# Graph attention and expert layer on one core: fewer, realigned edge visits, x handled ahead of the visit tables, and the first gathers ahead of the barrier

### What does this kernel compute?

```python
h = _layernorm(x)
ms = mean(h * h, axis=-1); h = h * rsqrt(ms + 1e-6) * rms_w
h = h @ W_down                                  # 1250 x 256
src = concat(src, loop); dst = concat(dst, loop)
xl = (h @ Wl).reshape(n, 4, 64)
xr = (h @ Wr).reshape(n, 4, 64)
msg = xl[src] + xr[dst]
act = where(msg > 0, msg, 0.2 * msg)
e = einsum('ehd,hd->eh', act, att)
m = segment_max(e, dst)
p = exp(e - m[dst])
denom = segment_sum(p, dst)
alpha = p / (denom[dst] + 1e-16)
out = segment_sum(alpha[..., None] * xl[src], dst)
x = x + out.reshape(n, 256) @ W_up
# then x = x + mlp(layernorm(x)) + product-key experts(layernorm(x)): not touched by the change
```

### What was edited?

- The list of edges is padded in front by 896 entries instead of 960, so the chunks are cut 64 edges away from where they were, and the real edges still fill 40 chunks; the visits number 40.
- VectorE handles the first group of x before it computes the table of visits, and the statistics of the other groups one group at a time. ScalarE, no longer VectorE, copies the projections out of PSUM.
- The first two gather buffers, the index buffers and xr3 move to memory that the projections leave free. GpSimd issues the 8 gathers of the first visit ahead of the barrier. SyncE waits for the store of xr after the barrier, just before the first load of xr rows.
- Sums and maxima of a node lie side by side in one row, in SBUF and in DRAM: the initial store of the state is one transfer instead of four, and the way back takes 5 transfers instead of 10.

```diff
@@ -83,8 +83,10 @@
 
         xs = sb("xs", [P, NT, D])
 
-        slot4 = sb("slot4", [P, (NT + 1) * HEADS * SLOT + KH * D])
-        acc_all = slot4[:, KH * D:].rearrange("p (t h s) -> p t h s", t=NT + 1, h=HEADS)
+        slot4 = sb("slot4", [P, (NT + 1) * 2 * ST + KH * D])
+        nodes = slot4[:, KH * D:].rearrange("p (t a s) -> p t a s", t=NT + 1, a=2)
+        acc_all = nodes[:, :, :, 0:HEADS // 2 * SLOT].rearrange("p t a (i s) -> p t a i s", s=SLOT)
+        m_all = nodes[:, :, :, HEADS // 2 * SLOT:ST]
         wup_s = slot4[:, 0:KH * D].rearrange("p (k n) -> p k n", k=KH)
         ident = sb("ident", [P, P])
         ident_b = sb("ident_b", [P, P], BF16)
...
@@ -164,13 +164,18 @@
         valid = carve(MAXV)
         visits_n = carve(MAXV)
 
+
+        late = at[0]
+        xr3 = carve((NT + 1) * 3 * HID, BF16).rearrange("p (t s n) -> p t s n", t=NT + 1, s=3)
+        gath = [carve(T * XW).rearrange("p (t n) -> p t n", t=T) for _ in range(2)]
+        idx = [carve(T, I32) for _ in range(U)]
+
         assert WS >= 4 * D
         xn = slot[1][:, 0:2 * D].rearrange("p (i d) -> p i d", i=2)
         xnt = slot[1][:, 2 * D:4 * D].rearrange("p (k c) -> p k c", k=KD)
         xr_rest = slot[0][:, 0:2 * HID].rearrange("p (t n) -> p t n", t=2)
 
         at[0] = g_at
-        gath = [carve(T * XW).rearrange("p (t n) -> p t n", t=T) for _ in range(2)]
         gath += [m[:, 0:T * XW].rearrange("p (t n) -> p t n", t=T) for m in slot[0:2]]
         wgt = carve(T * HEADS * SLOT).rearrange("p (t n) -> p t n", t=T)
         relu_t = carve(T * HID).rearrange("p (b n) -> p b n", b=2)
...
@@ -263,7 +268,7 @@
         Z_BANK = 5
         xl_dram = nc.dram_tensor("xl_rows", (NT * P, XW), F32, kind="Internal").ap()
         xr_dram = nc.dram_tensor("xr_rows", (ROWS, 3 * HID), BF16, kind="Internal").ap()
-        state_dram = nc.dram_tensor("state_rows", (2, ROWS, ST), F32, kind="Internal").ap()
+        state_dram = nc.dram_tensor("state_rows", (ROWS, 2, ST), F32, kind="Internal").ap()
         comp_dram = nc.dram_tensor("comp_rows", (NT, P, COMP), F32, kind="Internal").ap()
...
@@ -462,30 +468,35 @@
 
             sp.wait_ge(xl_ready, 1)
             sp.dma_start(xl_dram.rearrange("(t p) n -> p t n", p=P), xl).then_inc(xl_out, 16)
+            sp.wait_ge(tab_ready, 1)
+            sp.sem_inc(sp_turn, 1)
+            sp.dma_start(idx[0], src[:, bass.ds(chunk_of(sp, 0), T)]).then_inc(idx_in[0], 16)
             sp.wait_ge(xr_ready, 1)
             sp.dma_start(xr_dram.rearrange("(t p) n -> p t n", p=P), xr3.rearrange("p t s n -> p t (s n)")).then_inc(xr_out, 16)
-            sp.wait_ge(xr_out, 16)
             phase(sp, 1)
 
             def sp_edges(at):
                 v, u = at.v, at.u
                 c, b = chunk_of(sp, v), base_of(sp, v)
-                sp.wait_ge(idx_seen, v + 1)
-                sp.wait_ge(idx_free, v + 1)
-                sp.sem_inc(sp_turn, 1)
-                sp.dma_start(idx[u], src[:, bass.ds(c, T)]).then_inc(idx_in[u], 16)
+                if not isinstance(v, int) or v > 0:
+                    sp.wait_ge(idx_seen, v + 1)
+                    sp.wait_ge(idx_free, v + 1)
+                    sp.sem_inc(sp_turn, 1)
+                    sp.dma_start(idx[u], src[:, bass.ds(c, T)]).then_inc(idx_in[u], 16)
                 sp.wait_ge(drow_free, v + 1)
                 sp.sem_inc(sp_turn, 1)
                 sp.dma_start(drow, dst[bass.ds(c * P, CH)].rearrange("(o n) -> o n", o=1).broadcast_to((P, CH)))\
                     .then_inc(drow_in, 16)
                 sp.dma_start(dst_c[u], dst_cols[:, bass.ds(c, T)]).then_inc(drow_in, 16)
                 sp.wait_ge(xr_free, v + 1)
+                if isinstance(v, int) and v == 0:
+                    sp.wait_ge(xr_out, 16)
                 sp.sem_inc(sp_turn, 1)
                 sp.dma_start(xr_w[u][0:WN, :, :].rearrange("p s n -> p (s n)"), xr_dram[bass.ds(b, WN), 0:2 * HID]).then_inc(xr_in[u], 16)
                 sp.dma_start(xr_w[u][WN:P, 0, :], xr_dram[bass.ds(b, WN), 2 * HID:3 * HID]).then_inc(xr_in[u], 16)
 
             def rows_at(b):
-                return [state_dram[a, bass.ds(b, WN), :] for a in range(2)]
+                return [state_dram[bass.ds(b, WN), a, :] for a in range(2)]
 
             def load_state(b):
                 for a, rows in enumerate(rows_at(b)):
@@ -499,20 +510,17 @@
 
             def sp_front(at, after, then, far):
                 sp_edges(at)
-                for a in range(2):
-                    rows = state_dram[a, :, :].rearrange("(t p) s -> p t s", p=P)
-                    sp.dma_start(rows[:, :, 0:HH * SLOT], acc_all[:, :, a * HH:(a + 1) * HH, :].rearrange("p t h s -> p t (h s)")).then_inc(state_stored, 16)
-                    sp.dma_start(rows[:, :, HH * SLOT:ST], m_all[:, :, a * HH:(a + 1) * HH]).then_inc(state_stored, 16)
+                sp.dma_start(state_dram.rearrange("(t p) a s -> p t (a s)", p=P), nodes.rearrange("p t a s -> p t (a s)")).then_inc(state_stored, 16)
                 sp_edges(after)
                 sp_edges(then)
                 sp_edges(far)
-                sp.wait_ge(state_stored, 64)
+                sp.wait_ge(state_stored, 16)
 
...
                 b_out, b_in = base_of(sp, before.v - 1), base_of(sp, before.v)
                 store_state(before.v - 1, b_out)
-                sp.wait_ge(state_stored, 32 * before.v + 96)
...
-                for a in range(2):
-                    sp.dma_start(acc_all[:, 2 * g:2 * g + 2, a * HH:(a + 1) * HH, :].rearrange("p t h s -> p t (h s)"),
-                                 state_dram[a, 2 * g * P:(2 * g + 2) * P, 0:HH * SLOT].rearrange("(t p) n -> p t n", p=P)).then_inc(acc_back[g], 16)
+                sp.dma_start(nodes[:, 2 * g:2 * g + 2, :, :].rearrange("p t a s -> p t (a s)"),
+                             state_dram[2 * g * P:(2 * g + 2) * P, :, :].rearrange("(t p) a s -> p t (a s)", p=P)).then_inc(acc_back[g], 16)
             sp.dma_start(wq_s, wq_t.rearrange("(k p) n -> p k n", p=P)).then_inc(fw2_in, 16)
             sp.dma_start(wg_s, wg_t.rearrange("(k p) n -> p k n", p=P)).then_inc(fw2_in, 16)
...
@@ -585,19 +592,21 @@
             pool.wait_ge(const_ready, 8)
             pool.wait_ge(xl_out, 16)
             pool.sem_inc(idx_seen, U)
-            phase(pool, 1)
 
             def pool_front(at):
                 v, n, u = at.v, at.n, at.u
                 pool.wait_ge(idx_in[u], 16 * n + 16)
-                pool.wait_ge(wg_ready[0], v + 1)
-                pool.wait_ge(wg_ready[1], v + 1)
+                if not isinstance(v, int) or v > 0:
+                    pool.wait_ge(wg_ready[0], v + 1)
+                    pool.wait_ge(wg_ready[1], v + 1)
                 pool.tensor_tensor(pace_pool[:, u:u + 1], zero_pool[:], zero_pool[:], ALU.add).then_inc(idx_seen, 1)
                 for t in range(T):
                     pool.indirect_dma_start(gath[u][:, t, :], None, xl_dram[:, :],
                                             bass.IndirectOffsetOnAxis(ap=idx[u][:, t:t + 1], axis=0)).then_inc(g_in[u][t // HT], 16)
 
-            run_visits(pool, lambda at, after, then, far: pool_front(at), lambda at, before, after, then, far: pool_front(at), lambda at: None)
+            pool_front(Visit(0, 0, 0))
+            phase(pool, 1)
+            run_visits(pool, lambda at, after, then, far: None, lambda at, before, after, then, far: pool_front(at), lambda at: None)
             phase(pool, 2)
             phase(pool, 3)
...
@@ -631,17 +640,37 @@
         def _(act):
             act.sem_inc(xnt_ready, 1)
 
-            for n, t in enumerate((slice(0, 2), slice(2, NT))):
-                act.wait_ge(var_ready, 2 * n + 1)
+            def act_deviations(g):
+                t = slice(2 * g, 2 * g + 2)
+                act.wait_ge(var_ready, 2 * g + 1)
                 act.activation(nrm[:, 1, t], nrm[:, 0, t], ACT.Sqrt).then_inc(sd_ready, 1)
-                act.wait_ge(var_ready, 2 * n + 2)
+                act.wait_ge(var_ready, 2 * g + 2)
                 act.activation(nrm[:, 3, t], nrm[:, 2, t], ACT.Sqrt).then_inc(sd_ready, 1)
-                if n == 0:
-                    act.wait_ge(xnt_ps, 1)
-                    act.activation(xnt.rearrange("p k c -> p (k c)"), banks(0, 4), ACT.Copy).then_inc(xnt_ready, 1)
-            with act.Fori(1, NG) as g:
+
+            def act_turned_x(g):
                 act.wait_ge(xnt_ps, g + 1)
                 act.activation(xnt.rearrange("p k c -> p (k c)"), banks(0, 4), ACT.Copy).then_inc(xnt_ready, 1)
+
+            def act_z(g):
+                act.wait_ge(zt_ps, g + 1)
+                act.activation(zt.rearrange("p k c -> p (k c)"), banks(4), ACT.Copy).then_inc(zt_ready, 1)
+
+            def act_projected(g):
+                act.wait_ge(xlr_ps, g + 1)
+                t2 = slice(2 * g, 2 * g + 2)
+                act.activation(xl[:, t2, 0:HID], ps[:, 5:7, 0:HID], ACT.Copy).then_inc(xlr_ready, 1)
```

(181 more changed lines are left out.)

93 lines of the change are left out of this document (21 added, 72 removed).

### What did one profiled run look like?

One profiled execution on the slowest core, in us unless ns is written; L12 is line 12 of the kernel. 1 busy time (PEld: TensorE's weight loads), 2 busy tenths in 40 slices (PEclk: granted clock), 3 DMA queues, 4 the chain that ended last, 5 costly groups with the idle time before them and its releaser, 6 DMA issues.

```text
span 1676.1 us, 26752 instructions
## 1 busy us (share of the span) xinstructions
PE 1430.1 (85%) x8510; PEld 979.3 (58%) x8510; DVE 1124.8 (67%) x3331; ACT 393.0 (23%) x628; POOL 431.4 (26%) x421
## 2 busy tenths in 40 slices
PE   3953888787778787467999999979999999999997
PEld 1741555555545554334877877765767676767673
DVE  6762676767677675445477686867767686777773
ACT  0101454555455444212211121110100000000000
POOL 1004788888888887000000000000000000000000
PEclk9986889999999998778999999989999999999999
DMA  5027555555555558160100002331032121010121
GB/s 199 0 84 138 153 151 161 144 160 148 161 144 159 146 163 116 24 230 0 65 15 14 28 14 79 119 117 57 28 107 79 56 81 56 28 57 29 57 104 47
DMA packets 89310, 155.71 MB, mean 93 GB/s; under 512 B 28140, under 2 KB 55532, under 8 KB 89264
## 3 DMA queue, kind: packets, MB, share of 16 engines
q1 hardware_dynamic: 68144, 91.47, 17.0%
q0 software_dynamic: 21120, 63.66, 14.8%
HBM read 136.03 MB, written 19.05 MB: 93 GB/s over the span
## 4 chain that ended last, share of the span: by engine, by line
PE 51%; DVE 3%; PEld 1%; issue 1%; ACT 1%; DMA 0%; DVEq 0%; SPq 0%; PEldq 0%; ACTq 0%
PE ps L1589 16%; PE ps L1571 14%; PE ps L1532 12%; PE ps L1554 3%; PE ps L1499 3%; PE ps L1541 1%; PE ps L1580 1%; DVE arena L1261 1%; DVE arena L1269 1%; PEld ps L1571 1%; PE ps L1508 1%; PEld ps L1554 0%; ACT arena L720 0%; DVE xs L1127 0%; DVE xs L1287 0%
## 5 line engine op out<-in xcount | busy, mean ns | idle before, releaser
L1589 PE MATMUL ps<-slot,arena 128*128 128x512 f32 x480 | 212.3, 601 | 5.3 <-DVE arena L1281 2.9
L597 POOL DMA_INDIRECT slot<-xl_rows,arena x176 | 203.8, 1158 | 50.2 <-issue 48.6
L597 POOL DMA_INDIRECT arena<-xl_rows,arena x176 | 201.4, 1145 | 50.5 <-issue 48.6
L1571 PE MATMUL ps<-arena,slot 128*128 (+2 forms) x960 | 206.6, 376 | 2.9 <-ACT arena L771 2.9
L1571 PEld LDWEIGHTS ps<-arena,slot 128*128 128x128 f32 x960 | 182.5, 191 | 23.6 <-issue 3.7
L1261 DVE SCALAR_TENSOR_TENSOR arena<-arena 128x128 f32<-128x128 f32 x640 | 171.5, 346 | 12.6 <-DMA arena<-comp_rows 8.8
L1589 PEld LDWEIGHTS ps<-slot,arena 128*128 128x128 f32 x480 | 92.5, 193 | 116.1 <-issue 112.5
L1269 DVE SCALAR_TENSOR_TENSOR arena<-arena 128x128 f32<-128x128 f32 x480 | 136.8, 347 | 8.9
L1532 PE MATMUL ps<-arena,slot 128*128 (+2 forms) x640 | 136.7, 374 | 2.2 <-ACTq L377 2.2
L1532 PEld LDWEIGHTS ps<-arena,slot 128*128 128x128 f32 x640 | 121.5, 190 | 15.9 <-ACTq L377 2.6
L1287 DVE TENSOR_TENSOR xs<-xs,ps 128x2048 f32 (+1 forms) x20 | 45.8, 2288 | 126.2 <-PE ps L1589 125.8
(11 more groups left out here) (242 smaller groups left out, 2079.7 us busy)
## 6 DMA issues: line engine op xcount, KB each, us to landing
arena<-comp_rows SPq DMA_DIRECT2D x40, 576.5 KB, 3.7
arena<-in_dst SPq DMA_DIRECT2D x44, 512.0 KB
slot<-in_down_t POOLq DMA_DIRECT2D x3, 2048.0 KB, 8.7
slot<-in_up POOLq DMA_DIRECT2D x3, 2048.0 KB, 10.3
comp_rows<-arena SPq DMA_DIRECT2D x10, 576.5 KB, 3.0
xs<-in_x SPq DMA_DIRECT2D x4, 1024.0 KB, 10.4
out<-xs SPq DMA_DIRECT2D x4, 1024.0 KB
state_rows<-arena SPq DMA_DIRECT2D x90, 33.0 KB
```

The costliest lines, as they stand in the source:

```text
L597: pool.indirect_dma_start(gath[u][:, t, :], None, xl_dram[:, :], bass.IndirectOffsetOnAxis(ap=idx[u][:, t:t + 1], axis=0)).then_inc(g_in[u ...
L1571: last = pe.matmul(banks(6, 2)[:, j * GT:j * GT + n], dn_s[q][:, k, j * P:(j + 1) * P], hg[:, k, :], start=(k == 0), stop=(k == KD - 1))
L1589: last = pe.matmul(banks(2 + 2 * i + n), v_t[:, b, i * P:(i + 1) * P], up_s[q][:, b, n * 512:(n + 1) * 512], start=(b == 0), stop=(b == EB ...
```

### What were the times without the change?

| | before |
|---|---|
| median of 3 runs (lowest to highest) | 1681.43 us (1676.35 to 1681.67) |
| profiled execution: its time, and its span | 1678.09 us, 1676.1 us |
| granted TensorE clock, mean | 0.937 |
| PE busy | 1430.1 us (85%) |
| DVE busy | 1124.8 us (67%) |
| POOL busy | 431.4 us (26%) |
| ACT busy | 393.0 us (23%) |

### What did the forecast say?

Only projections (TensorE nearly full), the visits' start and their number (paced by GpSimd's gathers) could move; the rest is bound elsewhere. 47.5 + 16 + 11.5 + 2.5 = 77.5 us, so 1681.4 falls to 1604 us, range 1585 to 1624.

### Did it help?

The edit saved 5.2% of the run time.

The changed kernel took 1591.56 us (median of 3 runs, 1591.5 to 1595.42) against 1681.43 us before; the ratio is 0.9482, 95% interval 0.9447 to 0.9517. In a second set of 5 runs it took 1599.67 us (1594.8 to 1601.23) against 1679.29 us, ratio 0.9527 (0.9506 to 0.9548). The forecast was 1604 us, range 1585 to 1624.

The account below looks back on a forecast made before the run.

Parts of the forecast that it names:

- the term for the barrier: Projections: with x first, projection starts near 34 us and the barrier comes about 11.5 us earlier.
- Pace of the visits: Gather stretch: 343 steps of 1.486 us make a visit 11.9 us; four visits fewer remove 47.5 us.
- would reach the barrier about as late as VectorE: Ahead of the barrier: GpSimd arrives after issuing the first visit's gathers, some 10 us behind the xl store.
- From the barrier to the second visit's gathers: Start of the visits: state stored as whole rows takes 12.5 us instead of some 28, minus 16 us.
- tiny pieces: State's store after the barrier: its small pieces hold the queue 9.10 us and the next index load behind them.
- The way back of the sums: Return of the sums: ten issues of 5.02 us in all become five, minus 2.5 us.

Follow-up runs that it names:

- the realignment alone: The kernel before with only the front padding changed, 896 entries instead of 960, so 40 visits instead of 44: 1615.68 us against 1680.61, ratio 0.9634.

### Why was the prediction right on the total, and where its steps were wrong?

The forecast was 77.5 us less; 89.9 us (medians of the first set) and 79.6 us (of the second) were measured, and 82.5 us between the profiled spans. The main cause is the number of visits, 40 instead of 44, and among those that went the three that were only rounding: with the cut of the edge list moved by 64 edges and nothing else changed, the kernel took 1615.68 us instead of 1680.61, 64.9 us less by the medians and 61.5 us by the ratio, of the 80 to 90 us in all. That the sum came out is luck: the term for the barrier was 10.2 us too large, and a term of 17.1 us was missing.

- Pace of the visits. The forecast took a visit at the pace of GpSimd's gathers, and four visits at 47.5 us. The stretch from the second visit's first gather to the last gather of all shrank by 46.94 us. Right in mechanism and size, to within some 6 us: the same stretch was 5.5 us shorter with all 44 visits and the padded indices spread over many rows, so the kernel before lost some time to the repeated row there too (one wait for the state of 6.3 us between 600 and 665 us), and with the realignment alone it shrank by 53.3 us.
- The tail, missing. The forecast said nothing of what follows the last gather. That stretch fell from 46.04 to 28.98 us, 17.06 us more. Three visits of the kernel before were rounding, with all indices 0; their gathers read one row 3072 times. From 640 to 675 us the DMA engines were 85 to 98% busy and moved 80 to 104 GB/s in six of the seven stretches of 5 us (185 in the other), where steady visits run at 55% and 155 GB/s, and VectorE stood still for 13.89 us until the state had been stored and loaded beside them. With the padded indices spread over many rows, and all 44 visits kept, the kernel before took 1649.65 us instead of 1680.61, the tail fell to 29.7 us and no wait for the state was over 2.7 us. The step that failed was to price a visit without looking at what its gathers read.
- The barrier, over-priced. The forecast was that handling x first, with the second group turned without a wait, brings the barrier 11.5 us earlier. The work did come that much earlier: projection started at 33.59 (forecast 34), the xl rows left 13.4 us earlier, and VectorE reached the barrier at 110.4 instead of 123.8. But the barrier itself came only 1.3 us earlier, 125.44 against 126.72. The failed step was that GpSimd, with the first visit's gathers issued some 10 us behind the xl store, would reach the barrier about as late as VectorE: it counted the issues and not the landing. The last of the 8 gathers was issued by 116.7, 6.2 us after VectorE was through, and GpSimd's drain ahead of the barrier ended 7.7 us after that, since 896 of the visit's 1024 indices are 0. With those indices spread, the drain ended 2.3 us after the last issue and the barrier came at 119.55; with the gathers behind the barrier it came at 111.42.
- From the barrier to the second visit's gathers, 16 us forecast, 17.7 us measured (28.4 to 10.7). The size is right, and in part by luck. The forecast put all of it on the state stored as whole rows, down to 12.5 us. With the state stored that way but the first visit's gathers behind the barrier, this way took 20.3 us, 8.1 less than before; the other 9.6 us came from gathers that had landed before the barrier opened, and were paid for by the later barrier. Only with the padding spread as well did it take 12.8 us. The store of the state itself takes SyncE 0.58 us instead of the four issues that ran from 130.94 to 144.44, as forecast, but the cause given, tiny pieces, was only part of it: in the kernel before, with the padding spread, the last of the four issues took 2.99 us instead of 9.10, and the second visit began 5.3 us earlier. How the 8.1 us divide between the new layout and the index load that is no longer first in the queue was not taken apart.
- The way back of the sums, 2.5 us forecast, 0.4 us measured. Five issues take 2.46 us instead of 5.02, but VectorE can start on the sums 5.1 us after the last issue instead of 2.9: the same bytes arrive hardly sooner.
- The feature that names the change, the first visit's rows gathered ahead of the barrier, brought nothing that can be measured. With the gathers moved back behind the barrier the second visit began 4.4 us earlier and the kernel took 1594.98 us, ratio 0.9492 to the kernel before, against 0.9482 and 0.9527 for the changed kernel. With them behind the barrier and the padding spread it took 1586.86 us, 12.8 us less than the changed kernel in the same set of runs.

The slow row also reached transfers in another queue. The index load of the second visit, behind the same state store, was seen by GpSimd 13.3 us after its issue when the first visit's gathers of one row were under way, and 6.0 us after it when they read many rows. The Trainium skill, page "DMA: Bandwidth & Descriptors", section "Queues, rings and completion order", says that every queue has a ring on each of the same 16 engines, and that the semaphore write of a transfer lands only after every earlier write from that engine, across its queues. The trace agrees with that: 7.3 us of the 13.3 went away with an edit that touched only the other queue's addresses. Which part is sharing and which is the ordered write, these runs don't separate.

### What carries over to other kernels?

Padding is work with addresses: when padded entries are gathered, give them different rows, and look at DMA share against GB/s (here 0.92 at 81 against 0.55 at 155) to find the stretches where they have not got them. Before work is moved ahead of a barrier, ask what the engine's drain there will wait for, which for GpSimd's gathers here was their landing and not their issue; and price a rounded-up trip by what it leaves behind in the queues as well as by its pace. Where a count is rounded up to a multiple, one less can be worth a whole multiple: 41 visits were needed and 44 were run, and a cut that needs 40 runs 40.

### What did the runs show of the hardware that was not expected?

- While indirect gathers of one repeated 1040-byte row were under way, the DMA engines moved 80 to 88 GB/s and were 85 to 99% busy; in steady visits, with gathers of the same shape from many rows, they moved 155 GB/s at 55%, other loads included. The reason inside the memory wasn't tried.
- GpSimd's drain did not end before its indirect gathers had landed: it ended 7.7 us after the last issue with the repeated row (116.7 to 124.4) and 2.3 us with spread rows (116.3 to 118.6), each time within 0.7 us of the end of the last microsecond in which the DMA engines moved anything.
- A load in SyncE's queue was seen 13.3 us after its issue beside gathers of one repeated row in GpSimd's queue, and 6.0 us after it beside gathers of many rows.
- One issue of the state's store held SyncE for 9.10 us in the kernel before, and for 2.99 us with nothing changed but the rows that the first visit's gathers read.
